# Counting edges by windows of 8 rows with product one-hots, and register words that hold two places

### Which function is being tuned?

```python
def _L0_gnn_ref(feature, edge_src, edge_dst, W1, b1, W2, b2):
    msgs = feature[edge_src]
    neigh = jax.ops.segment_sum(msgs, edge_dst, num_segments=N_NODES)
    h = (1.0 + EPS) * feature + neigh
    ...
h = jnp.maximum(_layernorm(x, axis=-1), 0.0)
x = x + _L0_gnn_ref(h, src, dst, L0_gnn_W1, ...)
h = jnp.maximum(_layernorm(x, axis=-1), 0.0)
x = x + _L1_gnn_ref(h, edge_attr_64, edge_index, node_vec1, edge_weight1, ...)   # attention
h = jnp.maximum(_layernorm(x, axis=-1), 0.0)
x = x + _L2_gnn_ref(h, edge_index, ...)                                          # mean of neighbours
h = jnp.maximum(_layernorm(x, axis=-1), 0.0)
x = x + _L3_gnn_ref(h, src, dst, edge_weight, L3_gnn_W, L3_gnn_b)                # weighted sum
```

### Which lines change?

Windows of counts have 8 rows instead of 16, which gives 2,368 visits instead of 1,968, with 196 columns each; a PSUM bank holds two windows (16 slots). VectorE works on 16 visits at a time: `ba_mov` is no longer made by 16 instructions, but as the product of two small one-hots (the source block, and the row in the window with its two halves packed together), each made by one instruction for 16 visits. Three f16 tables (`hi`, `row`, `lo`) take the place of `key`, `scale` and `lo`, with fewer VectorE operations a batch in the index stage. The places of 16 visits are loaded as eight 32-bit words with two 16-bit numbers each, ScalarE evicts quads of slots, of the same 784 columns as the pairs of banks, and TensorE waits for `s_clear` once for eight visits, on the number of the last of them, instead of before each. In the attention stage `WeightBuild.visit` waits for `s_clear` before every second visit, on the number of the second of the pair.

```diff
@@ constants
-VR = 2 * WN
+CW = 4
+VR = 2 * CW
+CCOL = CW * NB
+SLOTS = 2 * BANKS
+SLOT = BANKS * 512 // SLOTS
+QUADW = 4
+UNIT = 2 * UV
+HOTS = 2 * UNIT
@@ index_tables
-            return visits, chain(ve.tensor_scalar(w.reg[:], w.wti[:], BANKS, None, ALU.add))
+            regs = chain(ve.tensor_scalar(w.reg[:], w.wti[:], w.banks, None, ALU.add))
+            return visits, chain(ve.tensor_copy(w.half_reg[:], w.reg[:])) if w is by_rows else regs
...
-            chain(ve.tensor_scalar(o, d, 0.0, None, ALU.is_ge), ve.scalar_tensor_tensor(out=l, in0=hi, scalar=-float(P), in1=srcs[:, r, :], op0=ALU.mult, op1=ALU.add),
-                  ve.scalar_tensor_tensor(out=k, in0=hi, scalar=float(WN), in1=d, op0=ALU.mult, op1=ALU.add), ve.tensor_scalar(dq, d, float(WN), None, ALU.is_ge))
-            chain(ve.scalar_tensor_tensor(out=o, in0=d, scalar=VR - 1.0, in1=o, op0=ALU.is_le, op1=ALU.mult), ve.scalar_tensor_tensor(out=k, in0=dq, scalar=-float(WN), in1=k, op0=ALU.mult, op1=ALU.add))
-            looked = chain(ve.scalar_tensor_tensor(out=k, in0=k, scalar=1.0, in1=o, op0=ALU.add, op1=ALU.mult))
+            looked = chain(ve.scalar_tensor_tensor(out=l, in0=hi, scalar=-float(P), in1=srcs[:, r, :], op0=ALU.mult, op1=ALU.add), ve.tensor_copy(k, hi))
@@ CountBuild
-    def hots(self, t, u0):
-        ve.wait_ge(self.s_vis, t + UV)
-        for u in range(UV):
-            ve.tensor_scalar(self.mov[:, u0 + u, :], c.iota, c.key[:, bass.DynSlice(t + u, 1)], c.scale[:, bass.DynSlice(t + u, 1)], ALU.is_equal, ALU.mult)
-        pairs_of_one_hots(ve, self.sta[:, u0 // 2:(u0 + UV) // 2, :, :], c.iota2, c.lo[:, bass.DynSlice(t, UV)], P).then_inc(self.s_hot, UV)
+    def hots(self, t, par):
+        u, visits = slice(par * UV, (par + 1) * UV), bass.DynSlice(t, UNIT)
+        row, hi, packed = self.row_hot[:, par, :, :, :], self.hi_hot[:, par, :, :, :], self.packed[:, par, :, :, :]
+        ve.wait_ge(self.s_hot, t + 1)
+        pairs_of_one_hots(ve, row, c.iota2, c.row[:, visits], VR, UV).then_inc(self.s_row, UNIT)
+        pairs_of_one_hots(ve, hi, c.iota2, c.hi[:, visits], NB, UV).then_inc(self.s_parts, UNIT)
+        ve.wait_ge(self.s_row, t + UNIT)
+        ve.scalar_tensor_tensor(out=packed, in0=row[:, :, 0:CW, :], scalar=LOW, in1=row[:, :, CW:VR, :], op0=ALU.mult, op1=ALU.add).then_inc(self.s_parts, UNIT)
+        ve.wait_ge(self.s_vis, t + UNIT)
+        pairs_of_one_hots(ve, self.sta[:, u, :, :], c.iota2, c.lo[:, visits], P, UV)
+        ve.wait_ge(self.s_parts, t * 2 + 2 * UNIT)
+        ve.tensor_tensor(self.mov[:, u, :, :, :], hi.unsqueeze(3).to_broadcast([P, UV, NB, CW, 2]), packed.unsqueeze(2).to_broadcast([P, UV, NB, CW, 2]), ALU.mult).then_inc(self.s_hot, UNIT)
 
-    def registers(self, t):
-        return self.nc.values_load_multi_w_load_instructions(self.c.wreg[0:1, bass.DynSlice(t, UV)], ...)[1]
+    def registers(self, unit):
+        return self.nc.values_load_multi_w_load_instructions(self.c.wreg[0:1, bass.DynSlice(unit * UV, UV)], ...)[1]
 
-    def visit(self, t, u, reg):
-        pe.wait_ge(self.s_clear, reg & TABLE)
-        if t is not None:
-            pe.wait_ge(self.s_hot, t + 2)
-        place = (reg % BANKS) * 512
-        pe.matmul(self.ps[:, bass.DynSlice(place, WCOL)], self.sta[:, u // 2, :, u % 2], self.mov[:, u, :], start=False, stop=True, skip_group_check=True).then_inc(self.s_vis, 1)
+    def visits(self, t, unit, par):
+        regs = self.registers(unit)
+        pe.wait_ge(self.s_hot, t + 2 * UNIT + 1)
+        slots = self.ps[:, :].rearrange("p (s n) -> p s n", n=SLOT)
+        for k in range(UNIT):
+            if k % UV == 0:
+                pe.wait_ge(self.s_clear, (regs[(k + UV - 1) // 2] >> 16) & TABLE)
+            u = par * UV + k // 2
+            slot = (regs[k // 2] >> 16) % SLOTS if k % 2 else regs[k // 2] % SLOTS
+            pe.matmul(slots[:, bass.DynSlice(slot, 1), 0:CCOL].rearrange("p a n -> p (a n)"), self.sta[:, u, :, k % 2], self.mov[:, u, :, :, k % 2].rearrange("p h d -> p (h d)"), start=False, stop=True, skip_group_check=True).then_inc(self.s_vis, 1)
@@ CountBuild.evict
-            for k in range(half):
-                act.wait_ge(self.s_vis, (ends[k] & TABLE) + self.ring)
+            for k in range(n):
+                act.wait_ge(self.s_vis, (ends[k] & TABLE) + HOTS)
...
@@ WeightBuild
-    def visit(self, t, u, reg):
+    def visit(self, t, u, regs):
-        pe.wait_ge(self.s_clear, reg & TABLE)
+        if u % 2 == 0:
+            pe.wait_ge(self.s_clear, regs[u % UV + 1] & TABLE)
...
-        place = (reg % WBANKS) * 512
+        place = (regs[u % UV] % WBANKS) * 512
@@ build_counts
-        with nc.vector.Fori(0, NVISV // ring) as i:
-            for u in range(0, ring, UV):
-                b.hots(i * ring + u, u)
+        with nc.vector.Fori(0, NVISV // HOTS) as i:
+            for par in range(2):
+                b.hots(i * HOTS + par * UNIT, par)
```

More of the change, by code:

```diff
@@ L12 @@
 BF16 = mybir.dt.bfloat16
-I16, I32 = mybir.dt.int16, mybir.dt.int32
+I16, I32, U16 = mybir.dt.int16, mybir.dt.int32, mybir.dt.uint16
 ALU = mybir.AluOpType
@@ L78 @@
 TABLE = (1 << 14) - 1
-assert max(NVIS, NVISV, NW + BANKS, NWV + BANKS) <= TABLE
-assert BOUNDS <= P and NPAD <= LAST and NB < NBV and NBV % 2 == 0 and NVISV % (3 * UV) == 0 and VGV <= VG
+assert max(NVIS, NVISV, NW + BANKS, NWV + SLOTS) <= TABLE
+assert BOUNDS <= P and NPAD <= LAST and NB < NBV and NBV % 2 == 0 and NVISV % HOTS == 0 and VGV <= VG and CCOL <= SLOT and UV + 2 * QUADW - 1 < SLOTS and SLOTS & SLOTS - 1 == 0 and WPBV % SLOTS == 0
 class Line:
@@ L109, with __init__ @@
 class WindowTables:
-    def __init__(self, sb, name, blocks, rows, visits):
-        self.blocks, self.rows, self.visits, self.units = blocks, rows, visits, rows
+    def __init__(self, sb, name, blocks, rows, visits, banks):
+        self.blocks, self.rows, self.visits, self.units, self.banks = blocks, rows, visits, rows, banks
         self.windows = blocks * P // rows
@@ L122, in __init__ @@
         self.where, self.under = (t(n, self.columns * self.groups, BF16) for n in ("where", "under"))
-        self.wt, self.wti, self.cti, self.reg = t("wt", self.groups), t("wti", self.groups, I32), t("cti", self.groups, I32), t("reg", self.groups, I32)
+        self.wt, self.wti, self.cti, self.reg, self.half_reg = t("wt", self.groups), t("wti", self.groups, I32), t("cti", self.groups, I32), t("reg", self.groups, I32), t("half_reg", self.groups, U16)
 def index_loads(nc, c, src, dst, edge_weight, sb):
@@ L137, in index_loads @@
     x.nodeid_i, x.tid_i, x.part_i, x.bound_i, x.vrow_i = (sb("ix_" + n, [P, m], I32) for n, m in (("nodeid_i", NBV), ("tid_i", VG), ("part_i", 2), ("bound_i", 1), ("vrow_i", P)))
-    x.by_rows, x.by_nodes = WindowTables(sb, "v", NBV, VR, NVISV), WindowTables(sb, "w", NB, WN, NVIS)
+    x.by_rows, x.by_nodes = WindowTables(sb, "v", NBV, VR, NVISV, SLOTS), WindowTables(sb, "w", NB, WN, NVIS, BANKS)
     G(pool.iota(x.nodeid_i[:], [[P, NBV]], channel_multiplier=1))
@@ L141, in index_loads @@
     G(pool.iota(x.part_i[:, 0:1], [[0, 1]], channel_multiplier=1))
-    G(pool.iota(x.vrow_i[:], [[WN, 2], [VR, WPBV], [1, WN]], channel_multiplier=0))
+    G(pool.iota(x.vrow_i[:], [[CW, 2], [VR, WPBV], [1, CW]], channel_multiplier=0))
     for t in (x.by_rows, x.by_nodes):
@@ L299, in visits_of, with store_visits @@
             chain(ve.tensor_copy(w.wti[:], w.wt[:]))
-            return visits, chain(ve.tensor_scalar(w.reg[:], w.wti[:], BANKS, None, ALU.add))
-        def store_visits(w, regs, first_d, reg_d):
+            regs = chain(ve.tensor_scalar(w.reg[:], w.wti[:], w.banks, None, ALU.add))
+            return visits, chain(ve.tensor_copy(w.half_reg[:], w.reg[:])) if w is by_rows else regs
+        def store_visits(w, table, regs, first_d, reg_d):
             wait(pool, regs)
@@ L305, in store_visits @@
                 S.dma(pool.dma_start(first_d.rearrange("(c q) -> q c", q=P), w.firstv_i[:]))
-                S.dma(pool.dma_start(reg_d.rearrange("(i p) -> p i", p=P), w.reg[:]))
+                S.dma(pool.dma_start(reg_d.rearrange("(i p) -> p i", p=P), table[:]))
         def gather_visits(w, sems, size):
@@ L314, in index_tables @@
         pool.wait_ge(x.s_tables, x.to_tables)
-        s_got = [c.early_sem(f"ix_got{q}") for q in range(VGV // GV)]
+        s_got = [c.early_sem(f"ix_got{q}") for q in range(-(-VGV // GV))]
         gather_visits(by_rows, s_got, GV)
@@ L329, in index_tables @@
         keys.gather()
-        store_visits(by_rows, regs_v, c.firstv_d, c.regv_d)
-        store_visits(by_nodes, regs, c.first_d, c.reg_d)
+        store_visits(by_rows, by_rows.half_reg, regs_v, c.firstv_d, c.regv_d.bitcast(U16))
+        store_visits(by_nodes, by_nodes.reg, regs, c.first_d, c.reg_d)
         wait(pe, keys.placed)
@@ L356, in index_tables @@
         for q, i0 in enumerate(range(0, VGV, GV)):
[L357 to L361, removed]
+            n = min(GV, VGV - i0)
@@ L362, in index_tables @@
+            r, par = slice(i0, i0 + n), q % 2
```

(108 more changed lines are left out.)

2 lines of the change are left out of this document (removed).

### What does the profiler show before the change?

How to read it: one execution, slowest core, us unless ns; L and a number is a source line. 1 busy time by engine, 2 the same in 40 slices (tenths; PEclk the granted TensorE clock), 3 DMA queues, 4 the chain that set the end, 5 groups by cost and what they waited for, 6 DMA issues and landing times. The chain is left out here.

```text
span 6497.1 us, 98670 instructions
## 1 busy us (share of the span) xinstructions
PE 4351.4 (67%) x26234; PEld 2782.0 (43%) x26235; DVE 3760.2 (58%) x6459; ACT 1545.0 (24%) x3023; POOL 2575.8 (40%) x2300
## 2 busy tenths in 40 slices
PE   3556536665994666666666666666666652599999
PEld 2333112224982333333333333333333332599888
DVE  3305679988875565555555555555555554996000
ACT  2343113453121001111222223233233323201000
POOL 2320370004964444444444444444444432585000
PEclk7679759987996777777877878777777775799999
DMA  7554522334643222333333333343344434366887
GB/s 140 135 157 126 146 96 100 127 148 166 230 171 104 61 79 80 96 91 99 101 103 108 112 115 118 119 128 117 112 129 129 127 118 141 143 233 243 304 292 270
DMA packets 594379, 912.05 MB, mean 140 GB/s; under 512 B 107452, under 2 KB 519442, under 8 KB 575022
## 3 DMA queue, kind: packets, MB, share of 16 engines
q1 hardware_dynamic: 413024, 521.23, 24.8%
q10 hardware_dynamic: 117359, 250.68, 10.5%
q0 software_dynamic: 63872, 138.75, 8.8%
HBM read 608.33 MB, written 311.94 MB: 142 GB/s over the span
## 5 line engine op out<-in xcount | busy, mean ns | idle before, releaser
L1967 POOL DMA_INDIRECT at_qg<-q_d,at_slot x1616 | 1567.3, 970 | 1738.4 <-DVE at_S L2094 1252.8
L988 PE MATMUL bw_ps<-bw_mov,bw_sta 128*128 128x392 bf16 x7056 | 1800.9, 374 | 570.1 <-issue 522.1
L988 PEld LDWEIGHTS bw_ps<-bw_mov,bw_sta 128*128 128x128 bf16 x7056 | 665.0, 106 | 1122.1 <-issue 917.6
L2010 PE MATMUL at_psk<-at_kp,at_hot 128*128 x4848 | 679.2, 243 | 659.2 <-issue 440.7
L2010 PEld LDWEIGHTS at_psk<-at_kp,at_hot 128*128 128x128 bf16 x4848 | 460.3, 105 | 1060.1 <-issue 888.7
L2088 DVE TENSOR_TENSOR at_qg<-at_qg,at_psk 128x816 f32<-128x816 f32 (+1 forms) x303 | 274.3, 905 | 1063.6 <-DMA et_dist<-in_edge_weight 885.4
L891 PE MATMUL ba_ps<-ba_mov,ba_sta 128*128 128x392 bf16 x1968 | 567.3, 382 | 392.2 <-issue 210.1
L876 DVE TENSOR_SCALAR ba_mov<-iota,key,scale 128x392 bf16<-128x392 f16 x1968 | 661.2, 409 | 149.3 <-PE ba_ps L891 95.7
L832 DVE TENSOR_TENSOR bw_mov<-bw_ps,lo 128x3136 bf16<-128x3136 f16 x294 | 524.3, 1783 | 253.7 <-remote 132.6
L1010 ACT COPY xall<-bw_ps 128x392 f32<-128x392 f32 x520 | 251.8, 484 | 1529.1 <-PE bw_ps L988 714.9
L972 DVE TENSOR_TENSOR bw_sta<-bw_raw,kw 128x1024 bf16<-128x1024 bf16 x882 | 554.7, 683 | 0.0
(11 more groups left out here) (539 smaller groups left out, 4935.7 us busy)
## 6 DMA issues: line engine op xcount, KB each, us to landing
tile<-adw_d SPq DMA_DIRECT2D x23, 6272.0 KB, 18.7
adw_d<-xall ACTq DMA_DIRECT2D x65, 1568.0 KB
adj_d<-ba_stage ACTq DMA_DIRECT2D x50, 1568.0 KB, 5.1
l0raw<-adj_d SPq DMA_DIRECT2D x50, 1568.0 KB, 6.5
tile<-adj_d SPq DMA_DIRECT2D x50, 1568.0 KB, 6.5
adw_d<-bw_stage ACTq DMA_DIRECT2D x33, 1568.0 KB
at_rel<-rel_d SPq DMA_DIRECT2D x101, 512.0 KB
et_attr<-in_edge_attr SPq DMA_DIRECT2D x48, 1024.0 KB
```

The lines of the kernel that those rows point to most:

```text
L988: ins = pe.matmul(self.ps[:, bass.DynSlice(place, WCOL)], self.sta[:, k, u // 2, :, u % 2], self.mov[:, u // 2, :, u % 2], start=False, st ...
L1967: pool.indirect_dma_start(out=qg[:, ring, b, :], out_offset=None, in_=q_d[:, :], in_offset=bass.IndirectOffsetOnAxis(ap=slot[:, ring, b:b ...
L2010: ins = pe.matmul(ps_k[:, at:at + KW], hot[:, par, sum(ROUNDS[:r]) + u, :], kp[:].rearrange("p j k n -> p (j k n)")[:, bass.DynSlice(place ...
```

### What were the times without the change?

| what | value |
|---|---|
| three runs | 6499.45, 6502.2, 6520.86 us, median 6502.2 us |
| profiled execution | 6498.93 us, span 6497.1 us, mean granted TensorE clock 0.815 |
| busy in the span | PE 67%, DVE 58%, POOL 40%, ACT 24% |
| stage of counts, 554 to 1505 us (951 us) | PE busy 567, DVE 804, ACT 310, POOL 178 us; granted clock 0.83 |
| most of the attention, 2250 to 5300 us (3050 us) | PE busy 1969, DVE 1776, ACT 753, POOL 1424 us; granted clock 0.79 |

### Did it help?

Faster: a run takes 3.2% less time than it did.

| | before | after |
|---|---|---|
| median, us | 6500.83 (8 runs, 6488.05 to 6520.86) | 6295.79 (8 runs, 6283.03 to 6302.64) |
| ratio of after to before | | 0.9681, 95% interval 0.9666 to 0.9696 |
| profiled execution, us | 6498.93 | 6266.81 |
| first to last matmul of the counts, us | 557.4 to 1504.4: 947.0 | 565.8 to 1305.1: 739.3 |
| attention, first to last product of queries and keys, us | 2020.9 to 5346.4: 3325.5 | 1828.0 to 5121.1: 3293.1 |

A forecast was written before the change was run, and what follows sets the result against it. The prediction took the counts to be bound by VectorE with TensorE close behind. From 6502 us it took 240 for the counts and 70 for the attention, giving 6190 us, 8 in 10 between 6050 and 6320.

The forecast's parts named there:

- VectorE bounds the counts, with TensorE close behind: Counts before the change: eight visits cost VectorE 3.7 us; TensorE takes 0.26 us between weight loads, up to 1.96 between octets.
- The new pace: Counts after the change: 16 visits take TensorE 4.8 us and VectorE 4.0 us; the larger sets the pace, 710 us in all.
- the 0.18 us: Counts after the change: TensorE's estimated time for one visit, argued from half the columns.
- The 951 us of the old stage: Counts before the change: their time taken as 246 octets of 3.9 us each.
- its 240 us: Counts: some 240 us less, from 951 us before to 148 units of 4.8 us, 710 us, after.
- The index stage: Index stage: gains three gathers and loses some VectorE work, about nothing in sum.
- The attention's term of 70 us: Attention: half of TensorE's waits on s_clear go, its instruction stream being partly the limit; 70 us less, the least certain term.
- The strongest way to the other side: Counts: product and small operations run at half pace, 6.8 us a unit, stage 1050 us, whole 6600 us; slower given 0.03.

### Why was the prediction right, and where its reasons were not?

**The outcome and its main cause.** The change made the kernel 205 us faster (6500.8 to 6295.8 us), inside the range of 6050 to 6320 us, at two thirds of the 310 us forecast. The main cause is that TensorE no longer waits on a register before every visit of the counts. With only that changed in the old kernel (a wait for four visits), the counts went from 947 to 792.5 us, 154.5 of the 208 us that the change took off them, and the kernel to 0.978 of its time. With the wait before every visit put back in the new kernel the counts went from 739 to 962 us, and the new kernel was no faster than the old one (6597.6 beside 6579.5 us); by an estimate half of these 222 us belong to a shift that the packed words add to every second wait, so that this run alone would overstate the wait. The product one-hots, the lower windows, the packed words and the wait for eight visits instead of four, put on top of fewer waits, give the last 53 us (792.5 to 739.3). The parts overlap, so that the split holds for this order of adding them; and each wait goes with the instruction that masks its number, which no run tells apart from it.

**"VectorE bounds the counts, with TensorE close behind" had the order wrong.** The prediction put eight visits, an octet, at 3.7 us for VectorE. A visit of the old kernel is four instructions in TensorE's queue: the mask, a register operation that computes the place, the weight load, the matmul. While GpSimd does nothing beside it, a visit comes every 0.25 us within an octet. Instructions of the old kernel's lines from 1000 to 1150 us, with duration as min/median/max in ns (PEldq is TensorE's queue):

```profile
L887 PEldq ALU_OP  x369: 32/32/36, 1000.1 to 1149.8; - x185
...
L891 PEldq FUSED_REGOPS  x370: 81/81/81, 999.9 to 1149.9; - x185
...
L881 PEldq TENSOR_LOAD <-ba_wreg x46: 589/592/1789, 1001.5 to 1148.3; - x46
```

and of the changed kernel:

```profile
L910 PEldq FUSED_REGOPS  x437: 81/88/138, 999.9 to 1149.0; - x146
...
L907 PEldq ALU_OP  x108: 36/36/36, 1005.4 to 1147.6; - x108
L896 PEldq TENSOR_LOAD <-ba_wreg x28: 587/592/1797, 1001.3 to 1149.3; - x28
```

The masks went from one a visit to one operation for four (a shift and a mask for eight visits), and the pace from 0.25 to 0.19 us a visit. When TensorE alone was relieved in the old kernel, by one wait for four visits, an octet fell from between 3.0 and 3.25 us to 2.9 us, with VectorE never idle: TensorE had held the pace, VectorE was close behind it, and 2.9 us, not 3.7, is what VectorE needs for an octet. The Trainium skill (Advanced Engine Details and Errata, Sequencer Loop) says that the sequencer executes control instructions itself and that other engine instructions can be read and queued meanwhile. These rows show the register operations at 32 to 138 ns each; how far the queue filled beside them no row shows.

**The new pace was forecast well, by a wrong reason.** A unit of 16 visits was put at 4.8 us for TensorE (16 x 0.18 + 1.9) and 4.0 us for VectorE. Measured were 4.7 us undisturbed and 4.02 us; with half of the product left out the pace stayed, so TensorE does set it. But the 0.18 us were argued from half the columns, and that they came near is luck: the old kernel with one wait for four visits took 0.18 to 0.20 us a visit with all 392 columns, and the new kernel with a wait before every visit took 0.26 us, where it had the mask alone, with 196. The waits made the pace. Half the columns came with a lower clock: the granted clock fell from 0.90 (953 to 1150 us of the old kernel) to 0.52 (1057 to 1150 us of the new one), close to the lower of its levels (1.2 and 2.4 GHz). At the lower level (0.53, 900 to 950 us) the old kernel's weight loads came up to 0.33 us apart within an octet, with 392 columns; half of that, an estimate, is 0.163 us for 196 columns, still below the 0.19 us. What the new kernel would do with 392 columns no run shows.

**The stretches beside GpSimd were not seen.** The 951 us of the old stage were taken as 246 equal octets of 3.9 us. The rows that the prediction went by spoke against it: from 1000 to 1400 us the one-hot made once for eight visits ran 122 times, 3.3 us each, and 246 of those are some 810 us. In truth there were octets of 3.0 to 3.4 us and two bad stretches: with GpSimd's gathers and gate held back until the counts were through, the old kernel's counts took 794 us and the new one's 691 us. So half of the counts' gain (105 of 208 us) is disturbance that went away. The forecast set an undisturbed new pace (710 us) against a disturbed old time (951 us); that its 240 us came near the measured 208 us is luck too, since it did not know that the new kernel would shake off most of the disturbance (153 us before, 48 us after). In the stretch of the gathers the median of the register operations that compute a place was 0.69 us instead of 0.08 (old kernel, 755 to 870 us):

```profile
L887 PEldq ALU_OP  x74: 3/32/712, 754.3 to 869.5; - x74
...
L891 PEldq FUSED_REGOPS  x73: 3/687/1394, 755.0 to 868.1; - x73
```

Both kernels without a wait for each visit ran through the gathers at 94% of their pace or more, both with one were slowed. Why the old one was slowed four times and the new one with its waits back only by 8 to 18% stays open.

**The index stage was put at about nothing and costs some 20 us.** The first matmul of the counts came at 538 to 557 us in the three traces with the old tables and at 564 to 571 us in the three with the new ones that are compared here, 548 against 567 us in the mean, one execution each (two more with the new ones, from the chip on which the kernel before took 6579.5 us, have 573 and 576 us). What lengthens it was not tried.

**The attention's term of 70 us was the term that was mis-sized most.** It stood for a wait before every second visit of the weight build instead of before each. With the old waits put back there alone the kernel took 6309.8 us, which makes the term 14 us by the medians and 28 us by the ratios to the old kernel (hardly clear of zero), and 24 us by the traces. Idle time that ends on "issue", 471 of 1800 us, was read as instructions that could be saved; it stayed as it was (484 us) when half of the waits went.

**The sum.** Counts -208, index stage +19 in the mean, attention -14 to -28: -203 to -217 us, against 205 measured. The counts' term is from one trace of each kernel, so that the agreement to a few us is no proof of the single terms.

**The strongest way to the other side did not come.** It was that the product of two broadcast operands runs at half the pace of the weight build's one-hot of the same 3136 elements, so that VectorE needs 6.8 us a unit. It runs at that one-hot's pace, 1.80 against 1.78 us.

### What carries over to other kernels?

Count a loop's instructions in the queue of the engine that steers it, waits on registers and address arithmetic among them, before halving its data: here one masked wait for four steps instead of one for each took 154.5 of the 208 us by itself. Read a stage's time as pace and disturbance apart, by work done in equal stretches, before dividing it by the number of steps. An idle time on "issue" says that the profile shows nothing that was waited for, not that fewer instructions will give it back; test it with one of them taken away.

### What did the runs show of the hardware?

- In TensorE's queue the register operations that compute a place took 0.69 us instead of 0.08 us (medians) beside GpSimd's indirect DMAs and SyncE's stores in the old kernel; the masks' median stayed at 0.03 us, with single ones up to 0.71 us. Those stalls ended with the gathers. The instruction queues moved a single packet between 760 and 865 us, so the trace does not show code loading as the cause; what it is stays open.
- GpSimd's gate and VectorE slow each other. In the new kernel, 925 to 1050 us, the product takes 4.06 us in the mean instead of 1.80, and GpSimd's reduction steps 2.04 us instead of 0.95 with the counts out of the way:

```profile
L892 DVE TENSOR_TENSOR ba_mov<-ba_hi,ba_packed 128x3136 bf16<-128x3136 bf16 x17 | 69.0, 4057 | 0.0
L1240 POOL TENSOR_TENSOR ga_prod<-ga_prod 128x784 f32<-128x784 f32 (+3 forms) x29 | 59.3, 2044 | 2.3
```

  The old kernel's tensor_scalar went from 0.38 to 1.68 us there, and GpSimd's steps stayed at 1.03 us. The Trainium skill (Advanced Engine Details and Errata, VectorE Performance Modes, Mode Summary) notes that VectorE's second SBUF port is shared with GpSimd, so that two-port VectorE instructions and GpSimd's block each other. The traces agree in that the two slow each other, and show that how the loss is shared depends on VectorE's instruction; in which mode either of them ran no row shows.
- TensorE's weight loads for matmuls of 392 columns started 0.16 us apart at a granted clock of 1.00 (the old kernel with one wait for four visits, 640 to 651 us) and 0.33 us apart at 0.52 (the same run, 958 to 974 us).
